# Macaron MoE block on one core: four weight staging buffers, two gathers ahead of scatters, final additions at other steps

**Profiler page.** How to read it: one execution, slowest core, us unless ns; L and a number is a source line. 1 busy time by engine, 2 the same in 40 slices (tenths; PEclk the granted TensorE clock), 3 DMA queues, 4 the chain that set the end, 5 groups by cost and what they waited for, 6 DMA issues and landing times.

```text
span 984.6 us, 28771 instructions
## 1 busy us (share of the span) xinstructions
PE 825.5 (84%) x9547; PEld 729.9 (74%) x9578; DVE 658.7 (67%) x1902; ACT 548.1 (56%) x1256; POOL 573.4 (58%) x543
## 2 busy tenths in 40 slices
PE   2483888898699999989999999488699988997894
PEld 2252777778598988989677789478598987897673
DVE  5794666676858767596797796486666635545565
ACT  3553556646466766676645566266466654664541
POOL 3673554578772476716578107527251577777775
PEclk9986889999899999999999999789799998998997
DMA  6855443555434555434443325144254553777732
GB/s 197 234 144 126 113 107 97 131 140 130 113 101 127 135 121 127 125 84 128 109 95 81 94 59 125 44 113 114 59 115 139 124 138 111 152 178 167 157 100 75
DMA packets 232791, 118.87 MB, mean 121 GB/s; under 512 B 141583, under 2 KB 223310, under 8 KB 232654
## 3 DMA queue, kind: packets, MB, share of 16 engines
q1 hardware_dynamic: 216270, 83.44, 34.1%
q0 software_dynamic: 16384, 33.59, 13.0%
HBM read 25.99 MB, written 59.51 MB: 87 GB/s over the span
## 4 chain that ended last, share of the span: by engine, by line
PE 30%; DVE 20%; POOL 18%; issue 11%; ACT 7%; DMA 3%; SPq 2%; ACTq 1%; POOLq 0%; DVEq 0%
POOL yg L537 13%; POOL slots_in L523 6%; DVE gl L1103 5%; PE yps L672 4%; PE yps L674 4%; PE yps L673 4%; ACT g L790 4%; PE hps L649 3%; DVE X L1043 3%; PE hps L650 3%; PE hps L648 3%; DVE st L884 2%; ACT xn L754 2%; PE c L616 2%; PE c L584 2%
## 5 line engine op out<-in xcount | busy, mean ns | idle before, releaser
L523 POOL DMA_INDIRECT slots_in<-xhl,idx x256 | 281.4, 1099 | 316.4 <-DVE idx L964 207.5
L790 ACT ACTIVATE g<-hps,b1t 128x256 f32<-128x256 f32 (+1 forms) x832 | 349.8, 518 | 119.5 <-PE hps L650 114.0
L672 PE MATMUL yps<-w2h,g 128*128 (+1 forms) x1920 | 346.0, 225 | 51.4 <-DVE gl L1103 51.4
L1103 DVE TENSOR_TENSOR gl<-g 128x1024 bf16<-128x1024 f32 x240 | 288.6, 1223 | 144.8 <-ACT g L790 141.8
L674 PE MATMUL yps<-w2h,gl 128*128 (+1 forms) x1920 | 345.2, 225 | 0.0
L673 PE MATMUL yps<-w2l,g 128*128 (+1 forms) x1920 | 345.2, 225 | 0.0
L537 POOL DMA_INDIRECT yg<-slots_out,gix x256 | 283.3, 1107 | 85.7 <-issue 77.4
L648 PE MATMUL hps<-xT,w1h 128*128 128x256 bf16 (+1 forms) x801 | 234.4, 293 | 17.5 <-issue 15.8
L649 PE MATMUL hps<-xT,w1h 128*128 128x256 bf16 (+1 forms) x832 | 245.8, 295 | 2.1 <-issue 0.5
L650 PE MATMUL hps<-xT,w1l 128*128 128x256 bf16 (+1 forms) x832 | 245.7, 295 | 0.0
L672 PEld LDWEIGHTS yps<-w2h,g 128*128 128x128 bf16 x1920 | 194.2, 101 | 58.2 <-issue 47.0
(11 more groups left out here) (140 smaller groups left out, 661.0 us busy)
## 6 DMA issues: line engine op xcount, KB each, us to landing
slots_out<-yout SPq DMA_DIRECT2D x88, 256.0 KB
slots_in<-xhl SPq DMA_DIRECT2D x16, 512.0 KB, 3.6
slots_in<-zero SPq DMA_DIRECT2D x54, 128.0 KB, 5.9
X<-in_L_attn_x_dram SPq DMA_DIRECT2D x8, 512.0 KB, 5.9
wst<-in_L_ffn_w_dram SPq DMA_DIRECT2D x16, 256.0 KB, 5.0
slots_in<-xhl,idx POOLq DMA_INDIRECT x256
yg<-slots_out,gix POOLq DMA_INDIRECT x256
out_dram<-X SPq DMA_DIRECT2D x32, 128.0 KB
```

Source lines behind the costliest of these rows:

```text
L523: pool.indirect_dma_start(xbuf[:, :], bass.IndirectOffsetOnAxis(idx[:, f % 2, a:a + 1], 0), xhl[:, f % 2, a % TILES, :], None).then_inc(sc ...
L672: pe.matmul(bank[:, t, :], gh, at_expert(w2h, e, cols), start=False, stop=False)
L790: last = act.activation(g32[:, n % 2, j, own], hps[j][:, own], ACT.Gelu, bias=b1t[:, bass.ds(e * HC + j, 1)])
L1103: dve.tensor_tensor(gl[:, g, j:j + 2, :], g32[:, g, j:j + 2, :], top_halves(g32[:, g, j:j + 2, :]), ALU.subtract)\
```

**Old kernel.**

- time, median of 3 runs: 989.21 us (987.22 to 991.84)
- profiled execution: time, span: 986.34 us, 984.6 us
- mean granted TensorE clock: 0.939 of full speed
- TensorE matmul busy: 825.5 us (84%)
- VectorE busy: 658.7 us (67%)
- ScalarE busy: 548.1 us (56%)
- GpSimd busy: 573.4 us (58%)
- scatter transfers, GpSimd: x256, 281.4 us busy, mean 1,099 ns
- gather transfers, GpSimd: x256, 283.3 us busy, mean 1,107 ns
- addition of gathered rows, VectorE: x256, mean 346 ns; 82.8 us idle before them, 77.2 of it for the gather's data
- chain that ended last, by engine: PE 30%, DVE 20%, POOL 18%, issue 11%, ACT 7%, DMA 3%

**Reference program.**

```python
x = x + 0.5 * ffn(layernorm(x))
x = x + attn(layernorm(x))
x = x + 0.5 * ffn(layernorm(x))

def ffn(x):        # 8 experts, the best 2 of each token, hidden size 512
    logits = xf @ gate_w + gate_b
    top_w, top_i = top_k(logits, 2)
    gw = softmax(top_w)
    for e in range(8):
        h = gelu(xf @ w1[e] + b1[e])
        out += combine[:, e:e+1] * (h @ w2[e] + b2[e])
    shared = gelu(xf @ ws1 + bs1) @ ws2 + bs2
    return out + shared

def attn(x):       # 16 heads; scores are taken between the head's 8 channels, over all 256 positions
    z = softmax(einsum('byq,byk->bkq', q, k) / sqrt(8))
    z = einsum('byz,bvy->bvz', z, v)
    return merge_heads(z) @ Wo.T
```

**Change tried.** Three things change. The staging of the experts' weights has four buffers for two, so that the load of expert n waits for the split of expert n-4, and loads and splits stand at other half steps. In `SENDS`, the gathers (3, 2) and (3, 3) stand ahead of the scatters (3, 0) and (3, 1) instead of behind them. The last combinations of phases 4 and 5 stand 4 to 8 half steps later and further apart, with their stores 10 half steps behind them for 16. Two small edits go with these: ScalarE takes the attention weights one plan entry later, and the second half of each combination also waits for the shared-expert additions. The order of the 120 blocks stays.

```diff
--- before.py
+++ after.py
@@ -29,6 +29,7 @@
 UNIT = UT * P
 UNITS = BT // UT
 RING = 4
+STAGED = 4
 AHEAD = 5
 PER_GROUP = 4
 
@@ -43,7 +44,7 @@
          ("R", 5), ("S", 3, 0, 8))
 
 
-START = ((-14, -9, -2, 4), (10, 18, 26, 34), (42, 55, 74, 87), (114, 127, 140, 153), (184, 192, 200, 206), (214, 220, 232, 238))
+START = ((-14, -9, -2, 4), (10, 18, 26, 34), (42, 55, 74, 87), (114, 127, 140, 153), (188, 196, 204, 212), (220, 228, 237, 244))
 
 FIRST_FFN = dict(stats1=-4, norm1=0, turn1=1, split=1, low=1, gate=1, route=2, gate_tanh=2, rank=3, take_ranks=3, slots=4, weights=4,
                  count=5, table=6, share=2)
@@ -52,17 +53,17 @@
 MIDDLE = dict(combine0=0, combine1=1, stats0=2, norm0=3, gram=5, ga=6, scores=7, soft1=8, head_tanh=8, turn0a=8, soft2=9, turn0b=9,
               ct=10, weff=11, out=12, att_add=13, stats1=13, norm1=14, turn1=15, split=15, gate=16, low=16, route=17, gate_tanh=18,
               rank=19, take_ranks=20, slots=20, weights=20, count=21, table=22, share=17)
-LAST = dict(combine0=0, combine1=1, store=16)
+LAST = dict(combine0=0, combine1=1, store=10)
 PLANS = (FIRST_FFN, SECOND_ROUTE, MIDDLE, MIDDLE, LAST, LAST)
 
 
-EXPERT_AT = (-12, -8, -7, -5, -4, -2, -1, 1, 2)
+EXPERT_AT = (-14, -10, -7, -6, -4, -3, -1, 1, 2)
 BIAS_AT = -10
 
 
 SENDS = (("f", 0, 0), ("f", 0, 1), ("f", 0, 2), ("f", 0, 3), ("f", 1, 0), ("f", 1, 1), ("g", 2, 0), ("f", 1, 2), ("g", 2, 1),
          ("f", 1, 3), ("f", 2, 0), ("g", 2, 2), ("f", 2, 1), ("g", 2, 3), ("f", 2, 2), ("g", 3, 0), ("f", 2, 3), ("g", 3, 1),
-         ("f", 3, 0), ("g", 3, 2), ("f", 3, 1), ("g", 3, 3), ("f", 3, 2), ("f", 3, 3), ("g", 4, 0), ("g", 4, 1), ("g", 4, 2),
+         ("g", 3, 2), ("f", 3, 0), ("g", 3, 3), ("f", 3, 1), ("f", 3, 2), ("f", 3, 3), ("g", 4, 0), ("g", 4, 1), ("g", 4, 2),
          ("g", 4, 3), ("g", 5, 0), ("g", 5, 1), ("g", 5, 2), ("g", 5, 3))
 
 
@@ -130,7 +131,7 @@
         b2p = sb("b2p", [3 * 32, 3, P], BF16)
         b2rep = sb("b2rep", [3 * 32, BT, P], BF16)
         sel = sb("sel", [3 * 32, NX, P], BF16)
-        wst = sb("wst", [P, 2, 2, hidden])
+        wst = sb("wst", [P, STAGED, 2, hidden])
 
         watt = sb("watt", [P, 4, P])
         wqT = sb("wqT", [P, P])
@@ -227,7 +228,7 @@
         c1 = psum("c1", [P, SEQS, P])
 
         xload = [sem(f"xload{i}") for i in range(PER_GROUP + 1)]
-        wload = [sem(f"wload{i}") for i in range(2)]
+        wload = [sem(f"wload{i}") for i in range(STAGED)]
         w_hi, w_lo = sem("w_hi"), sem("w_lo")
         gload, aload = sem("gload"), sem("aload")
         const_ready, pool_order = sem("const_ready"), sem("pool_order")
@@ -357,11 +358,11 @@
 
             def load_expert(n):
                 e = SH if n == 0 else n - 1
-                if n >= 2:
-                    sp.wait_ge(w_lo, 2 * (n - 1))
-                sp.dma_start(wst[:, n % 2, 0, :], ws1 if e == SH else w1[e]).then_inc(wload[n % 2], 16)
-                sp.dma_start(wst[:, n % 2, 1, :].rearrange("p (j d) -> p j d", j=HC),
-                             (ws2 if e == SH else w2[e]).rearrange("(j p) d -> p j d", p=P)).then_inc(wload[n % 2], 16)
+                if n >= STAGED:
+                    sp.wait_ge(w_lo, 2 * (n - STAGED + 1))
+                sp.dma_start(wst[:, n % STAGED, 0, :], ws1 if e == SH else w1[e]).then_inc(wload[n % STAGED], 16)
+                sp.dma_start(wst[:, n % STAGED, 1, :].rearrange("p (j d) -> p j d", j=HC),
+                             (ws2 if e == SH else w2[e]).rearrange("(j p) d -> p j d", p=P)).then_inc(wload[n % STAGED], 16)
 
             def store_shared(L, s):
                 f = feed(L, s)
@@ -429,7 +430,8 @@
             for n, w in enumerate((wq, wk, wv, wo)):
                 sp.dma_start(watt[:, n, :], w).then_inc(aload, 16)
             load_x(2)
-            load_expert(1)
+            for n in range(1, STAGED):
+                load_expert(n)
             shared_out = set()
 
             def parts(h):
@@ -447,8 +449,8 @@
                                     .then_inc(zero_ready, 16)
                     if "store" in at:
                         store_chunk(L, s)
-                for n in range(2, NX):
-                    if EXPERT_AT[n - 2] + 1 == h:
+                for n in range(STAGED, NX):
+                    if EXPERT_AT[n - STAGED] + 1 == h:
                         load_expert(n)
 
             for n in range(FIRST_STEP, LAST_STEP):
@@ -734,9 +736,9 @@
         def _(act):
             def weights_high(n):
                 e = SH if n == 0 else n - 1
-                act.wait_ge(wload[n % 2], 32 * (n // 2 + 1))
-                act.activation(w1h[:, e, :], wst[:, n % 2, 0, :], ACT.Copy).then_inc(w_hi, 1)
-                act.activation(w2h[:, e, :], wst[:, n % 2, 1, :], ACT.Copy).then_inc(w_hi, 1)
+                act.wait_ge(wload[n % STAGED], 32 * (n // STAGED + 1))
+                act.activation(w1h[:, e, :], wst[:, n % STAGED, 0, :], ACT.Copy).then_inc(w_hi, 1)
+                act.activation(w2h[:, e, :], wst[:, n % STAGED, 1, :], ACT.Copy).then_inc(w_hi, 1)
 
             def take_attention_weights():
                 act.wait_ge(wT_ready, 1)
@@ -825,9 +827,9 @@
                     if "turn1" in at:
                         take_xnT(n1, 0, c0)
                         take_xnT(n1, 1, c1)
+                    if "gate_tanh" in at:
                         if f == 0:
                             take_attention_weights()
-                    if "gate_tanh" in at:
                         gate_tanh(f)
                 for n in range(NX):
                     if EXPERT_AT[n] == h:
@@ -858,8 +860,8 @@
             def weights_low(n):
                 e = SH if n == 0 else n - 1
                 dve.wait_ge(w_hi, 2 * n + 2)
-                dve.tensor_tensor(w1l[:, e, :], wst[:, n % 2, 0, :], w1h[:, e, :], ALU.subtract).then_inc(w_lo, 1)
-                dve.tensor_tensor(w2l[:, e, :], wst[:, n % 2, 1, :], w2h[:, e, :], ALU.subtract).then_inc(w_lo, 1)
+                dve.tensor_tensor(w1l[:, e, :], wst[:, n % STAGED, 0, :], w1h[:, e, :], ALU.subtract).then_inc(w_lo, 1)
+                dve.tensor_tensor(w2l[:, e, :], wst[:, n % STAGED, 1, :], w2h[:, e, :], ALU.subtract).then_inc(w_lo, 1)
 
             def split_bias():
                 dve.wait_ge(b2_loaded, 16 * 6)
@@ -1034,7 +1036,7 @@
                 k = pass_no(L, s)
                 c = chunk_of(L, s)
                 dve.wait_ge(gathered[k % 2][ch], 16 * TILES * (k // 2 + 1))
-                if ch == 0 and Added.n:
+                if Added.n:
                     dve.wait_ge(y_added, Added.n)
                 if ch == 1:
                     settle()
```

**Estimate beforehand.** The prediction took three limits: late weight fetches at the start, gathers behind waiting scatters in the middle, GpSimd's last 128 gathers in the tail. The sum: 989.2 - 6 - 22 = 961 us, range 946 to 978.

**Outcome.** The kernel now needs 4.7% less time.

| | before | after |
|---|---|---|
| time, median | 988.97 us (987.22 to 991.84, 4 runs) | 943.07 us (941.69 to 943.70, 4 runs) |
| ratio | | 0.953, 95% interval 0.951 to 0.956 |
| span of the profiled execution | 984.6 us | 940.0 us |
| mean granted TensorE clock | 0.939 | 0.957 |
| TensorE, VectorE, GpSimd busy | 825.5, 658.7, 573.4 us | 813.9, 658.7, 571.0 us |

The kernel is 46 us faster.

A forecast was written before the change was run, and what follows sets the result against it.

The forecast's parts named there:

- The start: First routed block: with four buffers the last expert's weight fetch no longer follows the rows' order; about 6 us go.
- The middle: 600 to 700 us: gathers (3, 2), (3, 3) ahead of the scatters end VectorE's hold; 22 of 26 us TensorE idle gained.
- The tail: From 793.9 us: GpSimd's last 128 gathers, issued without a gap, need 181 us and only start earlier.
- this length doesn't change: Last 128 gathers: (1.107 + 0.305) us each, 181 us in all, the same after the change.
- The way to the other side: Tail: later additions free gather buffers late; 6 us more for each of six gathers, 35 us, to 996 us; slower 0.04.

**Why the prediction was too small.**

**What made the kernel faster.** The largest part, 31.1 us with it alone (956.48 for 987.58 us), is that the gathers of the combinations (3, 2) and (3, 3) are issued ahead of two scatters that wait for indices. Around blocks 68 to 80 VectorE waited 26.9 us for gathered rows, and TensorE 22.7 us for the subtraction that stood behind them in VectorE's program; after the change there is no wait for a gather there, and TensorE waits 0.2 us for the subtraction. The four weight buffers give 10.7 us alone, and the last additions further apart 0.7%, some 6 to 7 us, alone.

**The start: right in its cause, 6 us forecast, 9.8 measured.** The prediction took the first routed block to wait only for its own rows once the last weight fetch was out of the way, and took its matmul to come 5.8 us after their order. The term was too small for two reasons that the trace shows. The rows' order was done 1.7 us earlier too (78.70 for 80.40 us): SP waited for the scatters to land in both kernels, and the last scatter transfer before it ended at 74.06 instead of 75.76 us. And TensorE started 3.7 us after that order, not 5.8, held to the last by VectorE's split of the last expert. The gain had also to survive 120 blocks, and it did: with the staging alone the last gathers started 10.9 us earlier.

**The middle: right in its cause, mis-sized, 22 us forecast, 29.1 measured.** The prediction counted TensorE's idle time alone. The idle time of the twelve blocks fell by 21.9 us (29.4 to 7.5). That this is the 22 of the forecast is partly luck: the forecast took 26 us of idle time between 600 and 700 us and left 4 of them as normal, and both numbers were too low. What it left out is that the matmuls between the waits were slower: the granted clock was 0.89 over the twelve blocks before and 1.00 after, and the same matmuls took 96.82 and 89.58 us. The prediction quoted the clock of 0.83 in one window and gave it no price. The Trainium skill, page "TensorE: Matmul & The Clock Gate", Part 1, describes the low clock as the idle state that activity lifts; the trace agrees: the granted clock rose from 0.89 to 1.00 once the waits were gone, and to 0.98 with the swap of gathers and scatters alone.

**The tail: half right.** The prediction said that GpSimd issues the last 128 gather transfers without a stop, that this sets the end, and that the tail would move whole. It does set the end: with 8 of the transfers left out some 11 us went. The step that failed is "this length doesn't change" and, from it, that the additions further apart give nothing. The tail fell from 183.2 to 176.7 us. GpSimd waited for nobody in either kernel, but for 0.3 us before; its transfers themselves were shorter, 144.5 and 138.0 us for the 128.

The length of a transfer depends on what VectorE does beside it. Over the 256 gather transfers of the kernel after, one beside no VectorE instruction took 0.944 us on average and 0.97 at most (44 of them); one beside the subtraction `gl` alone took 1.235 us on average and up to 2.0 (94 of them). That the subtraction is the cause is shown by a run: with it made narrow in the last 28 blocks the tail lost another 16.0 us, though every transfer stayed. The prediction priced each transfer at 1.107 us, the mean of all 256 in the kernel before; there the last 128 took 1.129 us each and the first 128 1.085, so their length wasn't constant even there. And of the 77.2 us that VectorE waited for gathered rows, which the prediction set against the tail, 26.9 lay in the middle and 50.3 in the tail.

With the additions further apart the last block's subtraction starts 29.8 us before the end of the last transfer, for 12.0 before, and the last 22 transfers run beside a VectorE that only adds: they take 0.96 us each for 1.18, which is 4.8 of the 6.5 us. With the additions put back in the changed kernel the tail took 186.7 us and the time was 0.6% longer. This doesn't mean that fewer transfers met a subtraction. The tail holds 54 subtractions in both kernels, and more transfers ran beside one after the change (71 for 62). But 22 of the 54 stood right behind another subtraction before, and 14 do after. The transfers beside the second of such a pair were 16.8 us longer in sum than at 0.944 us each before, out of 23.6 us for the whole tail, and 7.8 out of 17.2 after. So what the additions changed seems to be how often VectorE, held by a gather, runs its subtractions one right after the other. That is read from the traces; no run sets it apart.

The Trainium skill, page "GPSIMD Engine Reference", section 8 (Key points), says that GpSimd shares its SBUF interfaces with VectorE and that VectorE instructions with two SBUF inputs contend for them. The subtraction has two such inputs and the trace agrees for it. The combination's `scalar_tensor_tensor` has them as well, and beside it alone a transfer took 0.998 us, so it costs far less; no run here shows why.

**The way to the other side** was that later additions free the gather buffers late and GpSimd waits for them. It didn't happen: between transfers GpSimd waited for nothing but 0.3 us of issue.

**The sum.** Forecast 6 + 22 + 0 = 28 us. Measured in the profiled executions 9.8 + 29.1 + 6.5 = 45.4 us, less a us lost on the way between these stretches: 44.6 us at the end of the last transfer.

**Left open.** From block 4 to block 8 two kernels, both with the new staging and the last additions at their old half steps, take 36.8 and 36.9 us. All the others, the kernels before and after among them, take 39.4 to 39.6 us. The difference lies in TensorE's matmuls: the same ones are busy 29.3 us in the first and 31.9 to 32.3 in the others, at a granted clock of 0.90 or 0.91 for 0.85 in the kernels before and after. Why the clock rises sooner in the two isn't known; the additions, which come hundreds of microseconds later, can hardly be the reason, and with one profile of each kernel it may be chance. In the comparison of the changed kernel with and without the additions at their new steps these 2.6 us work against the change, which gave 10.0 us in the tail and 7.8 at its end (932.5 for 940.3).

**What to carry to other kernels.**

An engine that issues transfers in one strict order should have those whose data is long there ahead of those that still wait for an index, if somebody is held by the first kind. Price a stall of TensorE by its idle time and by the slow matmuls that follow it: here 22 and 7 us. Where GpSimd's indirect transfers set the end, the length of that tail depends on what VectorE does meanwhile; making the wide subtraction of 28 blocks narrow took 16 us off it here, and leaving out 8 of the 128 transfers 10. Placing VectorE's other work so that such subtractions don't pile up behind a wait may give part of that without leaving anything out.

**What the runs showed of the hardware.**

Issuing one indirect transfer of 128 rows (a gather) took GpSimd 0.944 us with no VectorE instruction beside it, plus 0.30 us to the next. It did so at different loads of the DMA engines: 0.944 us in the kernel after and 0.945 in the tail of the one with the narrow subtraction, where the DMA share of the tail was 0.62 and 0.69. Beside VectorE's float32 to bf16 subtraction of 128x1024 elements (1.22 us each) it took 1.24 us on average, and up to 3.28 us where two such subtractions followed closely on additions. The second line is one such transfer in the kernel after, from the timeline (start us, us, instruction, idle before it):

```profile
885.60 1.09 POOL L539 DMA_INDIRECT yg<-slots_out,gix  x1 [0.30 <-issue]
886.99 3.28 POOL L539 DMA_INDIRECT yg<-slots_out,gix  x1 [0.30 <-issue]
887.10 2.35 DVE L1105 TENSOR_TENSOR gl<-g 128x1024 bf16<-128x1024 f32 x2
```

GpSimd's transfer of 886.99 us ends at 890.27, 0.8 us after the second subtraction. In the profile this shows only as GpSimd's own busy time; its waits name no other engine.
